# An attention and feed-forward layer: the input row's DMA at the head of SyncE's slot

## The edit

The block that issues the input of row b + 7, with its two waits, moves from the end of SyncE's slot to its head. The waits, the transfer and the buffers are the same.

```diff
             def slot(b):
+                n = b + 7
+                if n.here:
+                    if n.after(R):
+                        sp.wait_ge(x_turned, n.count(1, 1 - R))
+                    if n.after(X):
+                        sp.wait_ge(z1_ready, n.count(1, 1 - X))
+                    sp.dma_start(x_in[:, n.x, :, :], x_v[n.c]).then_inc(s_xin[n.r], 16)
                 n = b + 1
                 if n.here:
                     sp.wait_ge(max_ready, n.count(1, 1))
...
                             sp.dma_start(qk_st[start:start + rows, n.w].rearrange("p j a n -> p j (a n)"),
                                          split_pairs(n, d, s)).then_inc(s_stk[n.r], 16)
-                n = b + 7
-                if n.here:
-                    if n.after(R):
-                        sp.wait_ge(x_turned, n.count(1, 1 - R))
-                    if n.after(X):
-                        sp.wait_ge(z1_ready, n.count(1, 1 - X))
-                    sp.dma_start(x_in[:, n.x, :, :], x_v[n.c]).then_inc(s_xin[n.r], 16)
```

## What the kernel has to compute

```python
def attn(x, w_qkv, w_o, log_scale):
    q, k, v = split_heads(x @ w_qkv)                   # 16 heads of 8
    q, k = rotate(q, cos, sin), rotate(k, cos, sin)    # angles by position
    scores = einsum('bhqd,bhkd->bhqk', q, k) / sqrt(8)
    scores = where(causal, scores, -inf)
    return merge_heads(softmax(scores) @ v) @ w_o

def ffn(x, weight, bias):
    return mx_dequant(x) @ mx_dequant(weight).T + bias  # blocks of 32, 6-bit grid

x = layernorm(x + attn(x, ...))
x = layernorm(x + ffn(x, ...))
```

## The kernel as it stood

| | before |
|---|---|
| median of 3 runs | 545.44 us (541.01 to 548.12) |
| the profiled execution | 545.29 us, span 543.5 us |
| TensorE busy (matmul) | 424.4 us, 78% |
| VectorE busy | 376.2 us, 69% |
| ScalarE busy | 356.7 us, 66% |
| GpSimd busy | 329.8 us, 61% |
| mean granted TensorE clock | 0.908 of full speed |
| DMA moved | 48.82 MB, mean 90 GB/s |
| the chain that ended last: DMA x_in from the input | 12% of the span |

### One profiled run, no edit

How to read it: one execution, slowest core, us unless ns; L and a number is a source line. 1 busy time by engine, 2 the same in 40 slices (tenths; PEclk the granted TensorE clock), 3 DMA queues, 4 the chain that set the end, 5 groups by cost and what they waited for, 6 DMA issues and landing times.

```text
span 543.5 us, 22259 instructions
## 1 busy us (share of the span) xinstructions
PE 424.4 (78%) x8675; PEld 292.1 (54%) x8675; DVE 376.2 (69%) x1104; ACT 356.7 (66%) x777; POOL 329.8 (61%) x490
## 2 busy tenths in 40 slices
PE   2317879698888879889797979699798978888862
PEld 1114556465655656556564656466565656565541
DVE  5604647687877787858686867768585868888552
ACT  3212458487877777858685867768585867777762
POOL 8565616476766675748577756737486757522343
PEclk9997569899998998979898979989797989999995
DMA  2068463726666465563647354654637363530000
GB/s 82 15 121 134 90 120 71 130 49 111 106 110 111 82 115 96 109 110 87 119 87 122 71 112 84 115 90 103 111 80 128 63 122 69 108 84 14 24 21 19
DMA packets 49495, 48.82 MB, mean 90 GB/s; under 512 B 9840, under 2 KB 43120, under 8 KB 49392
## 3 DMA queue, kind: packets, MB, share of 16 engines
q1 hardware_dynamic: 49392, 47.41, 46.2%
HBM read 30.08 MB, written 16.78 MB: 86 GB/s over the span
## 4 chain that ended last, share of the span: by engine, by line
PE 26%; DMA 19%; SPq 15%; DVE 8%; issue 5%; ACT 4%; POOL 1%; ACTq 0%; POOLq 0%; DVEq 0%
DMA x_in<-in_L_attn_x 12%; DMA scratch<-parts 7%; PE ps_v L432 6%; SPq L317 5%; SPq L306 5%; PE ps_s L346 4%; SPq L292 4%; PE ps_a L510 3%; PE ps_o L502 3%; ACT probs_x L571 3%; DVE nmax L773 3%; PE ps_o L533 2%; PE ps_t L369 2%; PE ps_o L524 1%; PE ps_s L361 1%
## 5 line engine op out<-in xcount | busy, mean ns | idle before, releaser
L571 ACT ACTIVATE probs_x<-ps_t 128x512 f32<-128x512 f32 x256 | 149.0, 598 | 52.5 <-PE ps_t L384 50.8
L346 PE MATMUL ps_s<-qk_st 48*64 48x128 bf16 (+3 forms) x2048 | 136.5, 251 | 24.1 <-ACT probs_x L571 18.0
L369 PE MATMUL ps_t<-qk_st 50*64 50x128 bf16 (+3 forms) x2048 | 135.4, 246 | 3.9 <-issue 2.9
L346 PEld LDWEIGHTS ps_s<-qk_st 48*64 48x64 bf16 x2048 | 72.7, 112 | 77.3 <-issue 32.7
L776 DVE TENSOR_REDUCE nmax<-ps_s 128x2 f32<-128x512 f32 x128 | 83.2, 672 | 10.1 <-PE ps_s L361 10.0
L780 DVE TENSOR_REDUCE nmax<-ps_s 128x2 f32<-128x384 f32 x128 | 70.9, 554 | 24.9 <-PE ps_s L361 22.2
L361 PE MATMUL ps_s<-mask_s,ident_b 64*64 64x256 bf16 (+1 forms) x640 | 86.0, 267 | 0.0
L384 PE MATMUL ps_t<-mask_t,ident_b 64*64 64x256 bf16 (+1 forms) x640 | 83.9, 260 | 0.0
L432 PE MATMUL ps_v<-probs_x,v_st 128*32 128x256 f32 (+2 forms) x1536 | 82.4, 318 | 0.1
L960 POOL TENSOR_TENSOR parts<-rest,parts 128x512 bf16<-128x512 f32 x32 | 37.0, 1158 | 68.3 <-ACT parts L637 68.3
L369 PEld LDWEIGHTS ps_t<-qk_st 50*64 50x64 bf16 x2048 | 70.1, 110 | 7.7 <-issue 4.5
(11 more groups left out here) (91 smaller groups left out, 957.2 us busy)
## 6 DMA issues: line engine op xcount, KB each, us to landing
qk_st<-scratch SPq DMA_DIRECT2D x64, 192.0 KB
qk_st<-scratch SPq DMA_DIRECT2D x64, 128.0 KB
scratch<-parts SPq DMA_DIRECT2D x96, 64.0 KB, 2.4
scratch<-parts SPq DMA_DIRECT2D x32, 192.0 KB, 2.9
x_in<-in_L_attn_x SPq DMA_DIRECT2D x32, 128.0 KB, 6.6
qk_st<-scratch SPq DMA_DIRECT2D x64, 64.0 KB
out<-y_out SPq DMA_DIRECT2D x32, 128.0 KB, 2.6
qk_st<-nmax_t SPq DMA_DIRECT2D x128, 4.0 KB
```

What stands on the lines that cost most here:

```text
L346: nc.tensor.matmul(bank[64 * c:64 * c + 64, col:col + w], q_st[rows, n.w, 4 * c + a, KB * b:KB * b + KB], k_st[rows, n.w, 4 * c + a, 0:w], ...
L369: nc.tensor.matmul(bank[64 * c:64 * c + 64, col:col + w], k_st[rows, n.w, 4 * c + a, KB * b:KB * b + KB], q_st[rows, n.w, 4 * c + a, KB * ...
L571: nc.scalar.activation(probs_of(n, k), ps_t[k % len(ps_t)][:, :], ACT.Exp, scale=1.0 / math.sqrt(DH)).then_inc(probs_ready, 1)
```

## On the chip

The kernel now needs 9.9% less time.

The changed kernel takes 492.39 us (median of four runs, 488.39 to 499.45) against 544.98 us (four runs, 541.01 to 548.12): a ratio of 0.9014, 95% interval 0.8919 to 0.9109, so 9 to 11% faster. The forecast was 514 us, with a range from 499 to 535. The profiled execution of the changed kernel took 499.45 us (span 497.7), the longest of the four, while the other three had spans of 486.5 to 491.8; its numbers therefore show the gain too small rather than too large.

The account below looks back on a forecast made before the run. TensorE was taken as the busiest engine, 307.0 of 360 us, held up by late input rows. Some 40 us of waits, less a quarter to a third given back, left about 31 us of gain: 514 us, range 499 to 535.

Parts of the forecast that it names:

- the price of the slower clock: TensorE behind a wait: clock 0.75 against a mean of 0.92, so fewer pauses may bring a few us more.
- the part given back to the other engines: VectorE and ScalarE use TensorE's pauses to catch up; waits for probabilities grow, returning a quarter to a third of the gain.
- The input leaves about a slot earlier and its steady wait goes: SyncE's queue: input issued at about 239 instead of 257.67 us, some 19 earlier, so TensorE's steady-state input waits vanish.
- The moved wait for z1: Head of SyncE's slot: should cost nothing, as VectorE makes that z1 before the maxima SyncE waits for next.
- The rival named: SyncE's serial queue: maxima and stack loads slip 0.4 us a slot over 32 slots; about 558 us; slower by over 2%: 0.04.
- The waits for the input are worth some 40 us: TensorE, steady state: 32.2 us of input waits in 360 is 9%, some 40 us over the part with all stages running.

## Review

### Why the direction was right and the size was not

The main cause is the one that was forecast: TensorE no longer waits for the input row, 52.8 us of waits before and 2.1 after, and the kernel went from 544.98 to 492.39 us. With the input issued behind the maxima instead, still ahead of the output, the parts and the stacks, the kernel took 485.1 us, the whole gain: what counts is that the input lands before TensorE asks for it, and not the first place in SyncE's slot.

The forecast was a gain of 31 us; about 53 were measured. Two terms of its sum failed: the price of the slower clock, taken as a few us, and the part given back to the other engines, taken as a quarter to a third. Point by point:

- **The input leaves about a slot earlier and its steady wait goes: right.** It was argued that the row would go out some 19 us earlier, more than the longest steady wait of 4.2 us. In the changed kernel only the first row's wait, 2.1 us, is left.
- **The moved wait for z1, the residual sum that frees the input's buffer, costs nothing: right.** SyncE's waits show none for z1. The other wait that moved, for the transposes of an earlier row, held SyncE up once, for 2.9 us in the start. The rival named, that the maxima and stack loads are pushed back and TensorE waits for the stacks, shows up only in the start: 4.2 us of such waits in all, none behind 60 us.
- **The slower clock behind a pause is worth "a few us more": mis-sized, and the main miss.** The stretch at a clock of 0.75 behind a wait had been read, but not priced. One pair of slots had the price in it: before, the slot behind a wait took 15.03 us with TensorE busy for 14.29 at a clock of 0.80; after, such a slot takes 12.56 with 11.76 at 1.00. From the first row's maxima to the last row's TensorE's busy time fell by 12.9 us in the profiled execution of the changed kernel, where three slots behind pauses of its own still ran at 0.82 to 0.88; with the input behind the maxima, where all slots ran at 1.00, it fell by 20.5. Twelve idle pauses of 38.6 us in all, put back into the changed kernel, made it 55.3 us longer (547.67 us); the same twelve filled with matmuls whose result is thrown away gave 531.59. So about 16 of the 55 us are the clock. Its two levels are 1.2 and 2.4 GHz, and a slot's figure is a mean of both: in the kernel before, four passes of the query and key product (L510) took 1.84 us behind a wait and 1.10 elsewhere. The Trainium skill, "TensorE: Matmul & The Clock Gate", section "HAM oscillation — how this bites in real kernels", describes a kernel whose waits for DMA let the clock fall, so that the next tile begins slow each time. The trace agrees in the main: between 100 and 440 us of the kernel before, nine of the ten waits that lasted from 1.88 to 4.18 us were followed by a slot at 0.78 to 0.88, and where the wait is gone an undisturbed slot ran at 1.00.
- **A quarter to a third of the gain is given back to VectorE and ScalarE: wrong.** The waits for ScalarE's probabilities stayed at 18.0 and 18.3 us. In an undisturbed slot of 12.55 us VectorE is busy for 11.10 and ScalarE for 10.70 us; they keep up. What came back in the slots, some 7 us, is mostly pauses for which the trace shows no releaser, 10.1 us in that one execution against 3.9 before; with the input behind the maxima they came to 4.1, and all that came back in its slots was 1.7 us.
- **The waits for the input are worth some 40 us: right in size, in part by luck.** The rate of the middle of the span, 32.2 us in 360, was carried over the whole part in which all stages run, but the slots there held 34.6 us of these waits. The start of the kernel was given no term, and it gained 6.7 us: the first row's maxima come that much earlier, and 6.1 of it were lost again when the change was made from slot 0 on only. The two errors cancel. In the start 15.5 us of waits lay between 30 and 60 us, one of them 11.8 long; they are worth less than their length, because other waits take over there (stack loads 4.2 us, a copy of the queries and keys 3.9).

Put together from the profiles: 34.6 us of waits and 12.9 of faster matmuls in the slots, 6.7 in the start, less some 7 of other waits and 1.3 in the tail make the 45.8 us between the two profiled spans. The difference of the medians is some 7 us larger, as the profiled execution of the changed kernel was the longest of its four. With the input behind the maxima the same sum reads 34.6 of waits, 20.5 of faster matmuls and 5.7 in the start, less 1.7 of other waits and 0.6 in the tail: 58.5 us between the spans.

Open: how much the start gives in time, since its share was read from marks in the traces and not separated by the timings; what the pauses without a releaser wait for; and whether the place behind the maxima beats the head of the slot.

### What to carry to other kernels

Price a TensorE wait by two slots, not one: compare the slot with the wait and the slot behind it with an undisturbed one, in length, in busy time and in the clock. A transfer whose own waits are long met does not belong at the end of a queue whose earlier entries wait for late results; early enough is enough, and it need not be first. Take waits from the whole span, and weigh those of the start apart: here other waits took much of them back.

### What was not expected of the hardware

A pause of some 2 to 4 us on TensorE was in most cases followed by a stretch at the lower clock: behind eleven of the twelve idle pauses put into the changed kernel (these eleven lasted 2.79 to 4.62 us) the next slot had a mean clock of 0.80 to 0.88. On the mean a pause cost about 1.3 us beyond its length (16 us over twelve pauses), in single pairs of slots 2 us. Five useless matmuls of 128 x 256 in float32 in each of the twelve pauses, 2.4 us of work every time, made the kernel 16 us faster than with the pauses left idle. The input of 128 KB took 6.6 us from issue to landing (median) right behind the stack loads, before the change and after it, and 3.8 us when it was issued behind the maxima; why is open.
